# Reordering the K/V stage and the loop entry of a two-layer gated cross-attention kernel

## The edit

SyncE loads the Wv chunks in front of the small loads; ScalarE and VectorE evict the first K jobs in front of gate constants and LayerNorm statistics, and the statistics of blocks 4 to 7 move into the loop over blocks. The last two V jobs stand behind the second and the fourth query block, in PSUM banks 2 and 3. GpSimd may split Wo once the last K job is done, and the waits in front of the first K load, the first scores and the first transposes are adapted to the new order.

```diff
+        def kv_bank(n):
+            return bank[n % 4] if n < len(JOBS) - 2 else bank[2 + n % 2]
...                                                       # SyncE
             load_x(0)
             load_x(1)
+            for a in range(8, 12):
+                load_first(a)
             for g, src in enumerate((g_xattn, g_ffn)):
...
             sp.dma_start(mask8[:, :], mask).then_inc(small_loaded, 16)
-            for a in range(8, 12):
-                load_first(a)
             for b in range(2, B):
                 load_x(b)
...
             for s in range(4):
+                sp.wait_ge(kv_stored[s], 16 * 2 * 7)
+            load_K(0, 0)
+            for s in range(4):
                 sp.wait_ge(kv_stored[s], 16 * 2 * 8)
-            load_K(0, 0)
...                                                       # GpSimd
-            pool.wait_ge(kv_mm, len(JOBS))
+            pool.wait_ge(kv_mm, len(JOBS) - HALF)
             for h in range(QUAD):
                 c = C_WO0 + h
                 split_static(c, raw[:, c % 4, :], Wo_r[:, 0, 0, h, :], Wo_r[:, 0, 1, h, :])
...                                                       # ScalarE
             for a in range(8):
                 first_hi(a)
+            job_hi(0)
+            for a in range(8, 12):
+                first_hi(a)
+            job_hi(1)
             act.wait_ge(small_loaded, 16 * 6)
             act.activation(gate[:, :], graw[:, :], ACT.Tanh).then_inc(gates_tanh, 1)
             act.copy(gw[:, 0], graww).then_inc(gatew_hi, 1)
-            for a in range(8, 12):
-                first_hi(a)
-            job_hi(0)
-            job_hi(1)
...
-            for n in range(5 + B, len(JOBS)):
+            for n in range(5 + B, len(JOBS) - 2):
                 job_hi(n)
...
             for h in range(QUAD):
                 q_high(h, h, 0)
+                if h % 2:
+                    job_hi(len(JOBS) - 2 + h // 2)
...                                                       # VectorE
             for a in range(8):
                 first_lo(a)
-            dve.wait_ge(gatew_hi, 1)
-            dve.tensor_tensor(gw[:, 1], graww, f32(gw[:, 0]), ALU.subtract).then_inc(gatew_lo, 1)
             ln_stats(0)
+            job_lo(0)
             ln_stats(1)
             for a in range(8, 12):
                 first_lo(a)
+            job_lo(1)
+            dve.wait_ge(gatew_hi, 1)
+            dve.tensor_tensor(gw[:, 1], graww, f32(gw[:, 0]), ALU.subtract).then_inc(gatew_lo, 1)
             ln_rows(0)
+            dve.wait_ge(gatew_lo, 1)
             ln_rows(1)
             ln_stats(2)
-            ln_stats(3)
-            job_lo(0)
-            job_lo(1)
+            job_lo(2)
             first_lo(12)
             first_lo(13)
-            job_lo(2)
+            ln_stats(3)
             first_lo(14)
             first_lo(15)
             job_lo(3)
-            for t in range(4, B):
-                ln_stats(t)
             job_lo(4)
             for b in range(B):
                 ln_low(b)
                 if b + 2 < B:
                     ln_rows(b + 2)
                 job_lo(5 + b)
-            for n in range(5 + B, len(JOBS)):
+                if b < HALF:
+                    ln_stats(HALF + b)
+            for n in range(5 + B, len(JOBS) - 2):
                 job_lo(n)
...
             for h in range(QUAD):
                 q_low(h, h, 0)
+                if h % 2:
+                    job_lo(len(JOBS) - 2 + h // 2)
...                                                       # TensorE, job(n)
-                if n >= 4:
+                if n >= len(JOBS) - 2:
+                    pe.wait_ge(kv_lo, LOS[n - 2])
+                elif n >= 4:
...
-                acc = bank[n % 4]
+                acc = kv_bank(n)
...
-            for n in range(NCTX + 6, len(JOBS)):
+            for n in range(NCTX + 6, len(JOBS) - 2):
                 job(n)
...
                 queries(h, bank[6 + h % 2], 0, h, 0)
+                if h % 2:
+                    job(len(JOBS) - 2 + h // 2)
...                                                       # TensorE, step: scores
                         if n is not None and n == 0:
-                            pe.wait_ge(kv_lo, LOS[-1])
+                            pe.wait_ge(kv_lo, LOS[-5 + k])
...                                                       # TensorE, step: transposes
                         if n is None or n >= 2:
                             pe.wait_ge(pt_lo, 2 * (16 * i + c - 2) + k + 1)
+                        else:
+                            pe.wait_ge(kv_lo, LOS[-2 + k])
```

More of the change, by code:

```diff
@@ L792, in job_hi @@
                         act.wait_ge(kv_stored[s % 4], 32 * (s // 4))
-                    dst, src = stage[:, s % 4, 0, :], bank[n % 4]
+                    dst, src = stage[:, s % 4, 0, :], kv_bank(n)
                 elif kind == "k1":
@@ L1061, in job_lo @@
                     hi, lo = stage[:, STORE[n] % 4, 0, :], stage[:, STORE[n] % 4, 1, :]
-                dve.tensor_tensor(lo, bank[n % 4], f32(hi), ALU.subtract).then_inc(kv_lo, 1)
+                dve.tensor_tensor(lo, kv_bank(n), f32(hi), ALU.subtract).then_inc(kv_lo, 1)
             dve.wait_ge(consts_made, 2)
```

## What the kernel has to compute

```python
x = x + tanh(g_xattn[0]) * xattn0(layernorm(x), ctx, Wq, Wk, Wv, Wo)

def xattn0(latents, context, Wq, Wk, Wv, Wo):
    hidden = concatenate([context, latents], axis=1)          # 8 x 256 x 512
    q = (latents @ Wq).reshape(b, 128, 4, 8, 128)
    k = (hidden @ Wk).reshape(b, 256, 4, 128)
    v = (hidden @ Wv).reshape(b, 256, 4, 128)
    attn = softmax(einsum('bqhgd,bkhd->bhgqk', q, k) / sqrt(128))
    return einsum('bhgqk,bkhd->bqhgd', attn, v).reshape(b, 128, 4096) @ Wo
# then: x += tanh(g_ffn[0]) * ffn0(layernorm(x)), and a second layer of the same kind
# (32 heads of 16, top-1 of 8 experts)
```

## Where the time went without the edit

| what | value |
|---|---|
| time, median of 3 runs | 1170.0 us (1169.0, 1170.0, 1172.32) |
| slowest run, and the span of the profiled execution | 1172.32 us, 1172.3 us |
| TensorE busy in the span | 1101.2 us (94%) |
| TensorE busy in 10 to 20, 20 to 30, 30 to 40 us | 10.00, 7.94, 8.08 us |
| TensorE busy in 110 to 120, 120 to 130, 130 to 140, 140 to 150 us | 10.00, 8.71, 9.51, 9.14 us |
| VectorE busy in 20 to 30 and 30 to 40 us | 9.79, 9.21 us |
| DMA share and rate in 120 to 130 us | 0.90, 281 GB/s |

### Profiler output for the unedited kernel

One profiled execution on the slowest core, in us unless ns is written; L12 is line 12 of the kernel. 1 busy time (PEld: TensorE's weight loads), 2 busy tenths in 40 slices (PEclk: granted clock), 3 DMA queues, 4 the chain that ended last, 5 costly groups with the idle time before them and its releaser, 6 DMA issues.

```text
span 1172.3 us, 16991 instructions
## 1 busy us (share of the span) xinstructions
PE 1101.2 (94%) x5884; PEld 930.9 (79%) x5884; DVE 631.1 (54%) x1125; ACT 497.2 (42%) x1176; POOL 370.3 (32%) x311
## 2 busy tenths in 40 slices
PE   7999999999999999999999999999979999996792
PEld 5788788888878888888888887777768889885582
DVE  6612455555545555455555576465766676766422
ACT  4322454455545545455545464403215444443230
POOL 2300433333333333333333254250343222206202
PEclk9999999999999999999999999999989999996697
DMA  9736522233222222322222332200123121213445
GB/s 295 209 113 193 178 83 82 82 91 99 83 82 81 82 81 88 100 83 83 81 82 88 101 96 85 62 10 1 37 88 104 38 59 60 60 55 109 153 154 178
DMA packets 97372, 113.89 MB, mean 97 GB/s; under 512 B 12360, under 2 KB 55112, under 8 KB 97296
## 3 DMA queue, kind: packets, MB, share of 16 engines
q1 hardware_dynamic: 94816, 104.71, 28.8%
q0 software_dynamic: 2480, 8.13, 2.0%
HBM read 79.76 MB, written 28.84 MB: 93 GB/s over the span
## 4 chain that ended last, share of the span: by engine, by line
PE 84%; DVE 8%; issue 2%; DMA 2%; POOL 2%; SPq 2%; ACT 1%; POOLq 0%; DVEq 0%; ACTq 0%
PE PS L402 23%; PE PS L404 23%; PE PS L403 23%; PE PS L1498 4%; PE PS L1681 4%; PE PS L1670 2%; PE PS L1658 1%; DVE stats L1035 1%; PE PS L1399 1%; DVE hrow L1044 1%; SPq L585 1%; PE PS L1710 1%; POOL Xscr L769 1%; PE PS L1750 1%; DVE arena L1157 1%
## 5 line engine op out<-in xcount | busy, mean ns | idle before, releaser
L402 PE MATMUL PS<-arena 128*128 128x512 f32 (+2 forms) x1140 | 427.3, 375 | 20.4 <-DVE arena L1029 6.7
L404 PE MATMUL PS<-arena 128*128 128x512 f32 (+2 forms) x1140 | 420.7, 369 | 0.0
L403 PE MATMUL PS<-arena 128*128 128x512 f32 (+2 forms) x1124 | 414.8, 369 | 0.0
L402 PEld LDWEIGHTS PS<-arena 128*128 128x128 f32 x1140 | 217.7, 191 | 60.7 <-issue 14.9
L404 PEld LDWEIGHTS PS<-arena 128*128 128x128 f32 x1140 | 217.0, 190 | 36.8
L403 PEld LDWEIGHTS PS<-arena 128*128 128x128 f32 x1124 | 214.5, 191 | 33.1
L678 POOL TENSOR_TENSOR work<-work,rinv 128x1024 f32<-128x1024 f32 x64 | 121.3, 1895 | 330.5 <-DVE rinv L1127 330.5
L857 ACT ACTIVATE work<-PS,nmax 128x256 f32<-128x256 f32 x256 | 118.9, 470 | 74.2 <-DVE nmax L1111 74.0
L1111 DVE TENSOR_REDUCE nmax<-PS 128x2 f32<-128x512 f32 x128 | 87.6, 686 | 80.8 <-PE PS L404 80.8
L850 ACT CAST arena_end<-PS 128x512 fp32r<-128x512 f32 x64 | 37.5, 586 | 176.9 <-PE PS L404 176.9
L402 PE MATMUL PS<-arena,arena_end 128*128 128x512 f32 x264 | 108.6, 411 | 2.2 <-DVE arena_end L1120 1.5
(11 more groups left out here) (151 smaller groups left out, 1336.6 us busy)
## 6 DMA issues: line engine op xcount, KB each, us to landing
arena<-Kscr SPq DMA_DIRECT2D x64, 256.0 KB, 2.8
arena<-Vscr SPq DMA_DIRECT2D x64, 256.0 KB, 2.6
raw<-in_Wq SPq DMA_DIRECT2D x32, 256.0 KB, 3.5
Kscr<-arena SPq DMA_DIRECT2D x32, 256.0 KB, 2.5
Vscr<-arena SPq DMA_DIRECT2D x32, 256.0 KB, 2.6
raw<-in_Wo SPq DMA_DIRECT2D x32, 256.0 KB, 3.5
raw<-in_expertT SPq DMA_DIRECT2D x32, 256.0 KB, 3.0
arena<-late SPq DMA_DIRECT2D x256, 16.0 KB, 1.8
```

The lines of the kernel that those rows point to most:

```text
L402: pe.matmul(acc, w[0], m[0], start=first, stop=False)
L403: pe.matmul(acc, w[0], m[1], start=False, stop=False)
L404: return pe.matmul(acc, w[1], m[0], start=False, stop=last)
```

## Measured

The edit cost 0.87% of the run time.

| | median | executions | before, median beside it | ratio, 95% interval |
|---|---|---|---|---|
| changed kernel | 1181.38 us | 6 (1173.63 to 1182.44) | 1169.59 us | 1.0087 (1.0062 to 1.0112) |

The change costs 0.87%, about 10.2 us (7.3 to 13.1); the two medians alone differ by 11.8 us. The profiled execution is the shortest of the six (1173.63 us, span 1171.9 us), and the one of the kernel before is among its longer ones (1172.32 us), so the two spans must not be compared. What can be compared is where each stage begins and what ends its waits.

What follows compares the result with a forecast made beforehand. TensorE, busy for 94% of the span, was taken to bound the kernel. From 1170.0 us, 3.5 us of early waits were subtracted and 9.0 us added for the loop's entry, giving 1175.5 us, range 1170.5 to 1180.

Steps and rivals of the forecast that it cites:

- the mechanism: Loop entry: first K load comes after last job's stores, gamma, beta and Wo, which four query blocks no longer cover.
- The last V job's eviction, its stores and the other issues stand in front of the K load: Loop entry, SyncE's program order: 1.4 us of eviction, then 4.2 us from the last stores to the K load.
- the sum: Loop entry, before the first K load: 1.4 us of eviction plus 4.2 us from last stores to that load.
- The K block lands in 2.8 us: Loop entry: with this landing, scores start 8.4 us after TensorE's last matmul instead of 1.4, so 7.0 us later.
- Wo's late load delays the first softmax rescale by 11 us: GpSimd at the entry: after Wo's splits the rescale begins 17.6 us after TensorE's last matmul instead of 6.6.
- the truth lies between 7 and 11: Loop entry: loss between 7.0 us for later scores and 11.0 us for the later rescale; 9 us was taken.
- the 9 us taken for the entry: Loop entry: loss of 9 us, chosen between 7 us for the scores and 11 us for the rescale.
- the path that raised it: Loop entry: Wo's load and four splits, 8 us, make the first softmax rescale begin 11.0 us later.
- two paths: Loop entry: K load to the scores, 7.0 us later, and Wo load to the first rescale, 11.0 us later.
- The early waits of 2.1 and 1.9 us: K/V stage, before first V job and a transpose: both should nearly go, 3.5 of 4.0 us counted.
- four statistics on VectorE: Before an early transpose: normalized rows stand behind these, making TensorE wait 1.9 us; spreading the statistics should nearly remove it.

## Review

### Why the prediction was half right

The forecast was 1175.5 us, 5.5 us slower, with slower at 0.7. The direction and the mechanism held, the size did not: the loss is 10.2 us (0.87%, interval 0.62 to 1.12%), and the median of 1181.4 us lies just above the range's upper end of 1180.

**The main cause** is the order of SyncE's queue at the loop's entry. The first K block was still issued behind the last stores, gamma, beta and Wo, while the four query blocks that had covered these loads were moved in front of the last V job. TensorE waited 11.9 us in front of the first scores. With only the loop entry changed and the early part as before, the kernel took 1184.1 us against 1171.5 us; with the K blocks, gamma, beta, Wo and the first V block issued in front of the last two V stores, and all else of the change kept, it took 1165.7 us against 1168.8 us. The changed kernel's loss turned into a gain of 0.26% (0.05 to 0.47%). The wait is 10.5 us longer than the one in its place before, and the lower clock behind it costs 1 to 2 us: together about 12 us, near the 12.7 us lost with only the entry changed; the early part gives back about 2 us.

Point by point:

- *The last V job's eviction, its stores and the other issues stand in front of the K load, and the weaker wait changes nothing.* Right: the first K load was issued 5.5 us after the end of the last V job (124.28 to 129.78), as the sum had it (1.4 + 4.2).
- *The K block lands in 2.8 us, so the scores start 7.0 us later relative to the last job.* This step failed. The wait grew from 1.4 to 11.9 us, by 10.5 us, since the block took 6.4 us from issue to scores. The median over the whole run was used for a stretch in which gamma, beta and Wo fill the queue; there, the K loads of the kernel before had a median of 6.4 us as well. Issued in front of gamma, beta and Wo, the same load landed in 2.9 us.
- *Wo's late load delays the first softmax rescale by 11 us, and the truth lies between 7 and 11.* The size was right (the rescale began 17.05 us after the last V job's end, forecast 17.6), but it ended no wait: it was done at 143.2 us, and TensorE was busy with scores and queries until the transposes at 145.95. That the 9 us taken for the entry lay nearer to the wait's growth of 10.5 us than 7 us do is luck, since the path that raised it ended no wait. The entry term of 9 us, a mean of two paths, was too small: with only the entry changed the loss was 12.7 us by the medians and 14.4 us by the ratio (1.23%, interval 11.0 to 17.8 us).
- *The early waits of 2.1 and 1.9 us go, 3.5 us of them count.* Mis-sized: alone, the early part took 1169.5 against 1171.5 us, a gain of 1.9 us by the medians, and the interval (0.8 us lost to 3.7 us gained) includes none. The 2.1 us in front of the first V job did go in all six traces with the new order, but it was the wait of one execution: in the run with the old early order and the new entry it was 0.2 us, as TensorE came to that job 1.3 us later (22.34 against 21.06 us). The other was put down to four statistics on VectorE. With these moved away a wait of 0.2 to 1.9 us came back in five of the six traces. There VectorE waits for the eviction of K job 2, which ScalarE does behind a context chunk that landed at 21.1 to 22.2 us; in the trace where it landed at 19.9 us there was no wait. The landing alone doesn't set the size: the wait was 1.9 us with a landing at 21.5 us, where the row itself took 1.54 instead of 0.54 us beside a split on GpSimd and TensorE came 1.0 us earlier, and 0.5 us with one at 22.2 us. No run moved that landing alone, so this cause is read from traces and not shown by an experiment.
- *Not forecast: the clock.* After the wait the granted clock was 0.50 (1.2 GHz) for 10 to 14 us, most of them idle; the first scores took 2.7 instead of 1.5 us. It adds little: with 48 matmuls that kept TensorE at work in the wait the clock stayed at 1.00, and the kernel still took 1180.3 us. From the first scores to the second rescale it took 8.6 us there, and 10.0 to 11.1 us in the three traces that have the wait (two of the changed kernel, one with only the entry changed). The Trainium skill, "TensorE: Matmul & The Clock Gate", section "HAM oscillation — how this bites in real kernels", warns of such a fall after waits for a DMA; the trace shows the fall, and here its price is 1 to 2 us.

What stays open: the second rescale of the changed kernel began 7.2 and 9.7 us later than before in its two traces, and 10 us were measured. The rest is within the interval. Part of it may lie in the hand-over described at the end: both traces of the changed kernel have its quicker order and the trace of the kernel before the slower one. Which order the executions without a trace had, and whether the change shifts how often each comes, isn't known.

### What to carry to other kernels

When work of the bottleneck engine is moved in front of an event, ask what was issued behind that event and hidden by that work: an in-order DMA queue keeps the loads behind the stores however weak their own waits are made. Read a transfer's landing time from the stretch it will stand in, not from the median of the run. And where two paths lead to one wait, take the later one and check that something waits for it, not the mean.

### What the runs showed of the hardware that was not expected

Between the first layer's feed-forward part and the second layer, VectorE normalizes two rows while GpSimd sets 4 x 2048 words to zero, and this goes in one of two ways. All such rows of the kernel before in 850 to 870 us (duration ns min/median/max, first and last start):

```profile
L1044 DVE TENSOR_SCALAR hrow<-X,meanvar,rstd x3: 528/546/7845, 849.7 to 864.4; 128x512 f32<-128x512 f32 x3
```

The same in the changed kernel, 858 to 872 us, where an earlier row lies outside the stretch:

```profile
L1051 DVE TENSOR_SCALAR hrow<-X,meanvar,rstd x2: 2101/2992/3884, 862.0 to 865.8; 128x512 f32<-128x512 f32 x2
```

TensorE's waits for rows in this part (total us, times, longest), and the memsets, before and in the changed kernel:

```profile
PE PS L1399 <- DVE hrow L1044: 9.1, 2, 7.5
856.68 7.04 POOL L716 MEMSET arena<- 128x2048 f32 x4
...
PE PS L1409 <- DVE hrow L1051: 5.1, 2, 3.5
862.03 7.59 POOL L721 MEMSET arena<- 128x2048 f32 x4
```

A row takes 0.55 us by itself. In the one case a single row stood for 7.8 us, until all four memsets were over (7.04 us in a row from 856.68), and TensorE waited 7.5 us; in the other the rows got in between memsets and TensorE waited 3.5 us. From the first memset to the end of the span the kernel before took 315.6 us and the changed one 309.9 us, without any change to that code: four more traces of the first order have 314.9 to 315.7 us, two more of the second 308.2 and 311.0 us. So the traces of the second order are some 4 to 7 us shorter from there on, of which 4 us are TensorE's waits; single executions of one kernel differ by as much here. The Trainium skill, "SBUF — State Buffer", section "SBUF: two separate sides", tells of a port pair that GpSimd and some operations of VectorE lock against each other for a whole instruction. The traces agree that a row can be shut out, and show a row shut out for four instructions in a row (7.8 us) as well as for one or two (2.1 and 3.9 us).
